# Unmasked decay matrices, a third mask buffer and per-tile dependencies in a Mamba-2 layer kernel

## What was changed

- The triangular -30000 matmul and its constant `TRIC` go. The product with `GTM`, which is masked already, zeroes the upper half. So that the unmasked exponential stays finite, VectorE adds the bias and takes the minimum with 30 in PSUM, one instruction per head; one exponential then covers the 4 heads.
- The masks rotate over three PSUM banks and three buffers in place of two, and `mask_front` and `mask_mid` run one group further ahead.
- The copy of the state to bf16 goes from VectorE to ScalarE.
- `ARN` gets a resource for each of its 16 tiles, `NRM` for each of its 8; readers name the tile, writers the tile and the whole.

```diff
 def mask_front(g):
-                    mi = g % 2
...
+                    mi = g % 3
+                    mb, rmb = MB3[mi], rMB3[mi]
                     for h4 in range(4):
                         h = 4 * g + h4
...
-                        P.op("PE", lambda e, h4=h4, mb=mb:
-                             e.matmul(
-                                 mb[:, h4 * 128:(h4 + 1) * 128],
-                                 IDB[:, :], TRIC[:, :], start=False, stop=True),
-                             reads=(rCONST,), writes=(rmb,), tag="mtri")
 def mask_mid(g):
...
                     for h4 in range(4):
                         h = 4 * g + h4
-                        P.op("ACT", lambda e, h=h, h4=h4, mb=mb, es=es, tmc=tmc:
-                             e.activation(
-                                 es[:, h4 * 128:(h4 + 1) * 128],
-                                 mb[:, h4 * 128:(h4 + 1) * 128], AF.Exp,
-                                 bias=tmc[:, 160 + h:160 + h + 1]),
-                             reads=(rmb, rtmc), writes=(res_,), tag="mexp")
+                        P.op("DVE", lambda e, h=h, h4=h4, mb=mb, tmc=tmc:
+                             e.tensor_scalar(
+                                 mb[:, h4 * 128:(h4 + 1) * 128],
+                                 mb[:, h4 * 128:(h4 + 1) * 128],
+                                 tmc[:, 160 + h:160 + h + 1], 30.0,
+                                 ALU.add, ALU.min),
+                             reads=(rmb, rtmc), writes=(rmb,), tag="md2")
+                    P.op("ACT", lambda e, mb=mb, es=es: e.activation(
+                        es, mb[:, 0:512], AF.Exp),
+                        reads=(rmb,), writes=esw, tag="mexp")
...
-                mask_front(0); mask_front(1)
-                mask_mid(0)
+                mask_front(0); mask_front(1); mask_front(2)
+                mask_mid(0); mask_mid(1)
                 yoff_grp(0)
                 ycsc_grp(0)
                 for g in range(8):
                     ydiag_grp(g)
+                    if g + 3 < 8:
+                        mask_front(g + 3)
                     if g + 2 < 8:
-                        mask_front(g + 2)
+                        mask_mid(g + 2)
                     if g + 1 < 8:
-                        mask_mid(g + 1)
                         yoff_grp(g + 1)
                         ycsc_grp(g + 1)
                     ycomb_grp(g)
...
-                    P.op("DVE", lambda e, q=q: e.tensor_copy(
+                    P.op("ACT", lambda e, q=q: e.activation(
                         PREVB[0:64, q * 512:(q + 1) * 512],
-                        PREV[0:64, q * 512:(q + 1) * 512]),
+                        PREV[0:64, q * 512:(q + 1) * 512], AF.Copy),
                         reads=(rPREV,), writes=(rPREVB,), tag="prevb")
...
-                             reads=(rwb, rNRM), writes=(rpb,), tag="inpmm")
+                             reads=(rwb, rNRMl[k]), writes=(rpb,), tag="inpmm")
...
-                        reads=(rDIAG, rARN), writes=(rpb,), tag="convmm")
+                        reads=(rDIAG, rARNl[t]), writes=(rpb,), tag="convmm")
...
-                    reads=(rARN, rPS[3], rCONST), writes=(rARN,), tag="yrap")
+                    reads=(rARNl[d], rPS[3], rCONST),
+                    writes=(rARN, rARNl[d]), tag="yrap")
...
-                        reads=(rwb, rARN), writes=(rpb,), tag="outmm")
+                        reads=(rwb, rARNl[k]), writes=(rpb,), tag="outmm")
```

More of the change, by code:

```diff
@@ L201, in _prep_inputs @@
     g["mask01"] = m01
-    jj, ii = np.mgrid[0:128, 0:128]
-    g["tripen"] = np.where(ii < jj, -30000.0, 0.0).astype(ml_dtypes.bfloat16)
     sg = np.zeros((H, 4, 512), dtype=ml_dtypes.bfloat16)
@@ L242, in build_program @@
     din("onesb", [128, 128], BF16); din("mask01", [128, 128], BF16)
-    din("tripen", [128, 128], BF16)
     din("sgrp", [H, 4 * 512], BF16)
@@ L276, in build_program @@
     MASK01 = sbuf("MASK01", [128, 128], BF16)
-    TRIC = sbuf("TRIC", [128, 128], BF16)
     SGRP = sbuf("SGRP", [H, 4 * 512], BF16)
@@ L305, in build_program @@
     YTM = sbuf("YTM", [128, DI], BF16, side="right")
-    GM = sbuf("GM", [128, 2 * 512], BF16, side="right")
+    GM = sbuf("GM", [128, 3 * 512], BF16, side="right")
     GTM = sbuf("GTM", [128, 4 * 128], BF16, side="right")
@@ L329, in build_program @@
     rXDT = res("XDT"); rXDD = res("XDD"); rYTM = res("YTM")
-    rGM = [res("GM0"), res("GM1")]
+    rGM = [res("GM0"), res("GM1"), res("GM2")]
+    rARNl = [res(f"ARN{i}") for i in range(16)]
+    rNRMl = [res(f"NRM{i}") for i in range(8)]
+    rARNall = (rARN,) + tuple(rARNl)
     rTMCl = [res(f"TMC{i}") for i in range(4)]
@@ L334, in build_program @@
     rCDRl = [res(f"CDR{i}") for i in range(4)]
-    rCDROW2 = res("CDROW2"); rMS2 = res("MSCR2")
+    rCDROW2 = res("CDROW2"); rMS2 = res("MSCR2"); rMS3 = res("MSCR3")
     rGTM = res("GTM"); rBTM = res("BTM"); rPREV = res("PREV"); rPREVB = res("PREVB")
@@ L355, in build_program @@
     setup_load(MASK01[:, :], dr["mask01"].ap())
-    setup_load(TRIC[:, :], dr["tripen"].ap())
     setup_load(SGRP[:, :], dr["sgrp"].ap())
@@ L504, in attn_layer @@
                     ALU.mult, ALU.mult),
-                    reads=(rRQ[qi], rPS[3], rCONST), writes=(rNRM,), tag="rmsap")
+                    reads=(rRQ[qi], rPS[3], rCONST),
+                    writes=(rNRM, rNRMl[k]), tag="rmsap")
             dbg_store(f"normed{li}_{qi}", NRM[:, :], (rNRM,))
@@ L509, in attn_layer @@
                 P.op("DVE", lambda e: e.memset(ARN[:, :], 0.0),
-                     reads=(rARN,), writes=(rARN,), tag="tail0")
+                     reads=(rARN,), writes=rARNall, tag="tail0")
                 P.op("DVE", lambda e: e.memset(BCRAW[0:64, :], 0.0),
@@ L545, in emit_inproj_group @@
                             ARN[:, t * XW + 4:t * XW + 4 + 512], pb[:, 0:512]),
-                            reads=(rpb,), writes=(rARN,), tag="xev")
+                            reads=(rpb,), writes=(rARN, rARNl[t]), tag="xev")
                     elif ob < 34:
@@ L670, in attn_layer @@
                 ARN[:, :].rearrange("p (t c) -> p t c", c=XW)[:, :, XW - 3:XW]),
-                reads=(rARN,), writes=(rARN,), tag="tail")
+                reads=(rARN,), writes=rARNall, tag="tail")
             P.op("DVE", lambda e: e.tensor_copy(
@@ L705, in attn_layer @@
                         reads=(rXDT, rtmc), writes=(rXDD,), tag="xdd")
+                PBB1F = PBB[1][:, :].bitcast(F32)
+                MB3 = [PSB[4], PSB[5], PBB1F]
+                rMB3 = [rPS[4], rPS[5], rPB[1]]
+                rMSl = [rMS, rMS2, rMS3]
                 def mask_front(g):
-                    mi = g % 2
-                    mb, rmb = (PSB[4], rPS[4]) if mi == 0 else (PSB[5], rPS[5])
+                    mi = g % 3
+                    mb, rmb = MB3[mi], rMB3[mi]
                     for h4 in range(4):
                         h = 4 * g + h4
-                        P.op("PE", lambda e, h=h, h4=h4, mb=mb, tmc=tmc:
-                             e.matmul(
-                                 mb[:, h4 * 128:(h4 + 1) * 128],
[L714 to L717, removed]
-                        P.op("PE", lambda e, h4=h4, mb=mb:
-                             e.matmul(
-                                 mb[:, h4 * 128:(h4 + 1) * 128],
-                                 IDB[:, :], TRIC[:, :], start=False, stop=True),
-                             reads=(rCONST,), writes=(rmb,), tag="mtri")
-                def mask_mid(g):
[L725 to L728, removed]
+                        P.op("PE", lambda e, h=h, h4=h4, mb=mb, tmc=tmc: e.transpose(
+                            mb[:, h4 * 128:(h4 + 1) * 128],
+                            tmc[:, 32 + h:32 + h + 1].broadcast_to([128, 128]),
+                            IDF[:, :]),
+                            reads=(rtmc, rCONST), writes=(rmb,), tag="mbc")
+                def mask_mid(g):
+                    mi = g % 3
+                    mb, rmb = MB3[mi], rMB3[mi]
+                    es = (ESCR[:, mi * 512:(mi + 1) * 512] if mi < 2
+                          else SQT[:, 0:512])
+                    res_ = rMSl[mi]
+                    esw = (res_,) if mi < 2 else (res_, rSQT)
                     gmap = GM[:, mi * 512:(mi + 1) * 512]
@@ L744, in mask_mid @@
                              ALU.mult),
-                         reads=(res_, rgtm), writes=(rgm,), tag="mgm")
+                         reads=esw + (rgtm,), writes=(rgm,), tag="mgm")
                 def yoff_grp(g):
@@ L774, in ydiag_grp @@
                 def ydiag_grp(g):
-                    mi = g % 2
+                    mi = g % 3
                     gmap = GM[:, mi * 512:(mi + 1) * 512]
                     rgm = rGM[mi]
-                    ydb, ryd = (PSB[mi], rPS[mi])
+                    ydb, ryd = (PSB[g % 2], rPS[g % 2])
                     for h4 in range(4):
@@ L855, in attn_layer @@
                         PBB[1][:, :].rearrange("p (t c) -> p t c", c=128)),
```

(11 more changed lines are left out.)

## What the kernel has to compute

```python
def _segsum_exp(cum):
    diff = cum[..., :, None] - cum[..., None, :]
    mask = jnp.tril(jnp.ones((cum.shape[-1], cum.shape[-1]), bool))
    return jnp.where(mask, jnp.exp(jnp.where(mask, diff, 0.0)), 0.0)
...
cum = jnp.cumsum(dA.reshape(b, c, CS, h).transpose(0, 3, 1, 2), axis=-1)
Lm = _segsum_exp(cum)
Y_diag = jnp.einsum('bcihn,bcjhn,bhcij,bcjhp->bcihp', Cc, Bc, Lm, xc)
states = jnp.einsum('bcjhn,bhcj,bcjhp->bchpn', Bc, decay_states, xc)
_, prev = jax.lax.scan(step, init, ...)        # state from chunk to chunk
Y_off = jnp.einsum('bcihn,bchpn,bhci->bcihp', Cc, prev, jnp.exp(cum))
...
y = (Y_diag + Y_off + x * D) * silu(z)
y = y * rsqrt(mean(y * y) + EPS) * rms_w
return y @ out_w.T
```

## Where the time went without the edit

| | |
|---|---|
| time, median of 3 runs | 6891.37 us (6860.75 to 7029.27) |
| the profiled execution's own time | 6765.59 us |
| its span | 6764.1 us |
| PE busy | 4489.7 us (66%) |
| DVE busy | 1801.0 us (27%) |
| ACT busy | 1294.9 us (19%) |
| chain that ended last | PE 51%, DVE 19%, DMA 12%, ACT 9%, issue 8% |

### Its profile

The page is one execution under the profiler, slowest core; times in us unless marked ns, Lnnn a source line. Parts: engine busy times, 40 slices in busy tenths (PEclk is TensorE's granted clock), DMA queues, the critical chain, the costliest instruction groups (busy, mean ns, idle before and its releaser), DMA issues.

```text
span 6764.1 us, 63132 instructions; the slowest of 8 cores (6695.4 to 6764.1 us)
## 1 busy us (share of the span) xinstructions
PE 4489.7 (66%) x21952; PEld 2063.7 (31%) x21952; DVE 1801.0 (27%) x3801; ACT 1294.9 (19%) x3079; POOL 550.0 (8%) x420
## 2 busy tenths in 40 slices
PE   1454644644645536446446422799999999999999
PEld 0132231231322312312312200344444444444444
DVE  3444244243353352442443425020000002000000
ACT  0332231330323321412303300201000011101000
POOL 0000100100001001001000000111111111111110
PEclk9865855756757658558567565899999999999999
DMA  3320702504405308016035030787777888787778
GB/s 107 36 19 7 71 1 24 53 1 37 41 1 48 30 1 77 1 19 58 1 30 47 1 49 18 111 78 75 76 79 77 84 107 78 74 77 75 76 74 111
DMA packets 1166042, 342.77 MB, mean 51 GB/s; under 512 B 1150210, under 2 KB 1150338, under 8 KB 1162658
## 3 DMA queue, kind: packets, MB, share of 16 engines
q0 software_dynamic: 1145344, 287.86, 44.8%
q1 hardware_dynamic: 20386, 50.87, 2.5%
HBM read 601.36 MB, written 25.17 MB: 93 GB/s over the span
## 4 chain that ended last, share of the span: by engine, by line
PE 51%; DVE 19%; DMA 12%; ACT 9%; issue 8%; DVEq 1%; ACTq 0%; SPq 0%; POOLq 0%
PE PSB L1035 26%; PE PSB L533 5%; PE PSB L999 5%; DVE XDD L702 4%; ACT YSC L767 4%; ACT ESCR L734 3%; PE PSB L894 3%; DMA WA<-outw 3%; PE PSB L1066 2%; DMA WC<-inw 2%; DMA ULD<-uspill 2%; PE PSB L658 2%; DVE ARN L858 1%; DVE ARN L883 1%; DMA WB<-w 1%
## 5 line engine op out<-in xcount | busy, mean ns | idle before, releaser
L1035 PE MATMUL PSB<-RESID,WH 128*128 128x512 bf16 x4096 | 902.4, 384 | 0.1
L1035 PE MATMUL PSB<-ABUF,WH 128*128 128x512 bf16 x4096 | 884.7, 379 | 0.3 <-DMA WH<-h 0.3
L1035 PEld LDWEIGHTS PSB<-RESID,WH 128*128 128x128 bf16 x4096 | 404.9, 99 | 497.2 <-issue 58.8
L1035 PEld LDWEIGHTS PSB<-ABUF,WH 128*128 128x128 bf16 x4096 | 400.6, 98 | 484.1 <-issue 1.7
L1074 DVE SCALAR_TENSOR_TENSOR YSC<-PSB,FSC_s,ULD 128x512 f32<-128x512 f32 x16 | 12.0, 751 | 1906.1 <-PE PSB L1066 1857.7
L782 PE MATMUL PSB<-XDT,GM 128*128 128x64 bf16 x1024 | 95.1, 232 | 602.5 <-DVE GM L740 602.5
L734 ACT ACTIVATE ESCR<-PSB,TMC 128x128 bf16<-128x128 f32 x1024 | 374.4, 366 | 595.6 <-PE PSB L719 522.6
L767 ACT ACTIVATE YSC<-PSB,TMC 128x64 f32<-128x64 f32 x1024 | 319.7, 312 | 339.4 <-PE PSB L754 266.5
L712 PE MATMUL PSB<-IDF,TMC 128*128 128x128 f32 x1024 | 342.1, 413 | 0.0
L391 POOL DMA_DIRECT2D WH<-h x128 | 214.6, 1676 | 1555.3 <-PE PSB L1035 1543.3
L894 PE MATMUL PSB<-ARN,WA 128*128 128x512 bf16 x512 | 171.7, 509 | 215.3 <-DVE ARN L883 110.9
(11 more groups left out here) (128 smaller groups left out, 5284.5 us busy)
## 6 DMA issues: line engine op xcount, KB each, us to landing
WH<-h POOLq DMA_DIRECT2D x128, 1024.0 KB, 11.5
WC<-inw POOLq DMA_DIRECT2D x48, 512.0 KB, 8.1
WA<-inw POOLq DMA_DIRECT2D x40, 512.0 KB, 7.9
WB<-inw POOLq DMA_DIRECT2D x40, 512.0 KB, 8.1
uspill<-RESID SPq DMA_DIRECT2D x2, 8192.0 KB, 24.9
ULD<-uspill SPq DMA_DIRECT2D x64, 256.0 KB, 3.2
WA<-outw POOLq DMA_DIRECT2D x32, 512.0 KB, 7.5
WB<-outw POOLq DMA_DIRECT2D x32, 512.0 KB, 7.1
```

Source lines behind the costliest of these rows:

```text
L1035: P.op("PE", lambda e, k=k, wb=wb, pb=pb, rhs=rhs: e.matmul(pb[:, 0:512], wb[:, k * 128:(k + 1) * 128], rhs, start=(k == 0), stop=(k == N_ ...
```

## A guess before measuring

It took ScalarE to bound the old mask groups, and VectorE's in-order additions and wait for the exponential the new ones. +112 (groups) - 67 (projections) - 19 (convolution, state copy) = +26 us gave 6917 us, range 6825 to 7020.

## Timing with the edit

Run time went up by 1.1%.

The changed kernel is a little slower. Its median is 6907.89 us (6811.35 to 7249.28, 38 runs), that of the kernel before in the same series 6865.6 us (6739.23 to 7217.81, 38 runs). The ratio is 1.011, with a 95% interval of 1.007 to 1.015: about 76 us of 6866. Some executions of any kernel here run with a lower granted clock on one half of the chip and take some per cent longer: medians and ranges take in all executions, ratios only the undisturbed ones, which is why a ratio isn't the quotient of two medians. The profiled execution took 6884.93 us.

The account below looks back on a forecast made before the run.

Parts of the forecast that it names:

- within 2%: Whole kernel: time changes by less than 2% either way, chance 0.78; faster by over 2% had 0.08, slower 0.14.
- The eight groups: Mask groups of a chunk: 3.25 us a group against 3.06, span 22.0 to some 25.5 us, +112 us in all.
- the further look-ahead doesn't help: Mask groups: running mask work further ahead brings nothing, since VectorE itself waits inside each group; no size given.
- The state copy on ScalarE: End of a chunk: the copy leaves VectorE, 0.34 us saved 32 times; with the convolution's start -19 us.
- The out-projection: Per-tile ARN: only the first block's matmuls move under the end of ARN's scaling, saving 5.3 us a quarter, times 8.
- The in-projection: Per-tile NRM: only the first block's matmuls move under NRM's scaling, saving 3.1 us a quarter, times 8.
- The removed triangular matmuls give nothing: Mask groups: these matmuls are hidden, as groups wait on ScalarE, not TensorE; removing them saves nothing.
- The strongest way to the other side: Mask groups: additions take 0.29 us and overlap, a group costs at most 3.06 us, all gains stay: 6805 us.

## Looking back

### Why the prediction was right, and which terms were off

**Main cause.** The kernel became 1.1% slower because VectorE, which issues in program order, now carries a closed loop through ScalarE in each of the 8 mask groups of a chunk: four bias additions (1.75 us), a wait of 0.79 us for the exponential that they feed, the product with C·B and the addition that makes y (0.34 us each from start to start). And the loop can't begin before VectorE has finished XDD, the 32 scalings of x for the state (11.1 us), while the old exponentials, which needed only TensorE's result, ran beside it. Issuing the product one group later, with the same work on every engine, took the group from 3.22 to 2.33 us and the chunks of a quarter from 236.9 to 213.7 us, -186 us over the kernel; its ratio to the kernel before was 0.9836 (0.9669 to 1.0003), against 1.011 (1.007 to 1.015). Taking back the mask part alone (triangular matmul, bias in the exponential, two banks, one group of look-ahead), with per-tile reading and the state copy on ScalarE kept, gave 217.9 us a quarter and a ratio of 0.9904 (0.9774 to 1.0034). The mask part therefore costs about 152 us, and the rest gives back about 85 us (18 in the chunks, 45 at the out-projection, 13 at the in-projection, 8 at the convolution).

**The forecast.** It said 6917 us from 6891, a sum of +26 us, and "within 2%" as likeliest. The median came at 6908 us, but of a series in which the kernel before had 6866 us; the ratio is 1.011 where 1.004 was forecast. That the two medians lie 9 us apart is therefore luck of the series. The direction was right and so was the mechanism of the group, and the size was too small by some 40 to 50 us, mostly in two terms: the end of a chunk (+38 us, left out) and the in-projection (12 us too much).

- *The eight groups, +3.5 us a chunk, +112 us.* The forecast had VectorE add, wait for the exponential, multiply and add y in each group. Right as far as the last product. An addition took 0.357 us and 0.46 from start to start, four together 1.75 us where 1.73 was forecast, the exponential 0.597 where 0.64 was; a group 3.22 where 3.25 was. XDD's end to the last product grew from 21.2 to 24.7 us. Most of it isn't the group's pace (3.06 to 3.22): before, ScalarE took the first two groups' exponentials under XDD, and now the first product alone comes 2.5 us after XDD. By the third product the changed kernel is 2.4 us behind, and the five groups after it add 1.1 us.
- *The end of a chunk: the term that was missing.* The sum let the state stage, in which the chunk's state is updated, begin as long after the last product as before (0.87 us). The state stage's first copy on VectorE, of the decay row, stands behind the last three y additions, which the longer look-ahead puts behind the last product. The last two of them need scalings that ScalarE starts only behind the last exponential, 8 in one row of 2.95 us, and the last addition waits for the end of that row. Last product to that copy: 2.12 us before, 3.32 after, +1.2 us, times 32 +38 us. With the look-ahead back at one group it was 2.12 us again and the quarter's chunks 3.7 us shorter. The forecast's "the further look-ahead doesn't help" was right about the groups and too kind: the look-ahead costs about 30 us.
- *The state copy on ScalarE, -11 us.* It was 17 or 18 us: the stretch from the first decay copy to the last transfer of y shrank from 17.6 to 17.1 us a chunk, where 0.34 us was forecast from the last copy alone. No run shows where the rest comes from.
- *The out-projection, -5.3 us a quarter.* The forecast moved only the first block's matmuls under ARN's scaling. Measured -5.6 us, 45 us in all, though with an exchange that it didn't have: the second block now takes 5.2 us in the mean of five cores instead of 3.6, and the gain holds, since the third block starts 5.5 us earlier behind the scaling (8.2 us instead of 13.7 on the slowest core) and waits for its weights either way.
- *The in-projection, -3.1 us a quarter, -25 us: mis-sized.* Measured -1.6 us against the kernel before (13 us in all) and -0.7 us against the changed kernel with whole-buffer waits (6 us), with a scatter of about 3 us between cores. The first block did move under NRM's scaling, but the second took 6.23 us where it had taken 3.61 in the same quarter. The rows, from the timelines of TensorE on core 5 of the changed kernel, and from the windows of the same core: length, busy us of PE, PEld, DVE, ACT and POOL with counts, granted clock, DMA share and GB/s.

```profile
729.50 0.59 PE L532 MATMUL PSB<-NRM,WA 128*32 128x512 bf16 x1 [0.27 <-DVE NRM L498]
731.13 6.23 PE L532 MATMUL PSB<-NRM,WB 128*64 128x512 bf16 x16 [1.04 <-DVE DSTACK L553]
```

```profile
722.00:731.00 9.00, 5.23 (x9) 0.85 (x9) 6.65 (x9) 0.00 (x0) 0.37 (x1) 0.50 0.00 0
731.00:740.00 9.00, 7.94 (x24) 3.25 (x24) 1.37 (x2) 0.60 (x1) 1.91 (x2) 0.70 0.62 58
```

The same two blocks on core 5 of the kernel before, timeline and windows:

```profile
725.05 3.57 PE L533 MATMUL PSB<-NRM,WA 128*32 128x512 bf16 x8 [7.07 <-DVE NRM L500]
729.65 3.61 PE L533 MATMUL PSB<-NRM,WB 128*64 128x512 bf16 x16 [1.04 <-DVE DSTACK L554]
```

```profile
725.00:729.60 4.60, 3.57 (x8) 1.01 (x8) 0.68 (x1) 0.00 (x0) 0.44 (x1) 0.56 0.00 0
729.60:734.10 4.50, 3.61 (x16) 1.67 (x16) 1.36 (x2) 0.00 (x0) 0.99 (x2) 1.00 0.96 94
```

Before, the first block ran dense, the clock rose behind it, and the second block had it at 1.00, that is 2.4 GHz. After, the eight matmuls of the first block are spaced by VectorE's scaling with about 0.27 us of idle time each, the clock stays at 0.50 (1.2 GHz), and the second block starts there (0.58 in the mean of its 6.23 us) and pays 2.6 us of the 3.1 us won. Not every quarter paid as much: on the six cores with complete matmul records, 48 quarters, the second block had been slow before too in 17. In the mean of the 48 it took 4.3 us before and 6.0 after, and the third block starts 0.5 us earlier behind NRM's scaling (12.8 us instead of 13.3, and 13.4 with whole-buffer waits). So 4 to 5 us over the kernel is what the early first block brings. The Trainium skill, "TensorE: Matmul & The Clock Gate", Part 1, says that the clock has two levels and follows how busy the array has been recently; these rows agree, 0.50 behind spaced matmuls against 1.00 behind dense ones in the quarter shown.

- *The removed triangular matmuls give nothing.* No run took them alone. It fits that ScalarE, not TensorE, ended the waits of the old groups (VectorE idled 2.30 us for ScalarE before a product in the kernel before, and again when the old masks were back).
- *The strongest way to the other side*, 6805 us by additions of 0.29 us that overlap, so that a group costs no more than the old 3.06 us, did not come: they took 0.357 us, each waiting for the one before. The groups did cost little more than that (3.22 us); the loss lies mostly at their start, behind XDD, and behind the last of them.

What stays open: where the rest of the in-projection's 13 us comes from, since cores differ by as much as that, and what the third bank and the earlier `mask_front` do by themselves, since no run takes them alone.

### What to carry to other kernels

When work moves from one engine to another, draw the loop in program order, not the sum of busy times: an engine that makes an input, waits for another engine's answer and then uses it pays the round trip in each round, and only a later issue of the use helps, not an earlier issue of the whole. Look as well at what the moved work is now queued behind (here XDD in front, the last y additions behind), and at the consumers that queue after it.
When a per-tile dependency lets matmuls start early, they run at the producer's pace, and the granted clock that the next block meets is part of the price.

### What the runs showed of the hardware that was not expected

- A wait on the engine's own last instruction seems to cost VectorE about 0.19 us. The product and the y addition, with no wait between them, start 0.34 us apart although the first takes 0.42; with the product issued one group later, it started 1.65 us after the first of four additions that took 1.75 us together, 0.1 us before their end. The bias additions, which wait for each other, take 0.357 us and start 0.46 us apart, 0.1 us after the end. The Trainium skill, "VectorE: DVE Perf Modes", section "The DRAIN you can't avoid", has eight chained copies taking as long with a semaphore after each as with one after the last. For these short operations the measurement points the other way, and it decides; but no run here takes the wait out of one and the same operation, and the operations compared differ in shape and in memory.
- A per-partition scalar seems to have a price: 0.357 us for the addition with one, PSUM to PSUM, 0.292 us for a plain copy of the same shape from PSUM (before). On ScalarE a 512-wide activation took 0.597 us without (the exponential of the masks) and 0.687 us with one (the convolution's). The operations differ otherwise too, so these are sizes, not a clean difference.
